# Two layers of a token transformer on one core: dense expert units in halves, loops written out, another prologue of the dense stage, no unread matmuls ahead of the expert tiles

## The chip, the cores and the metric

The kernel runs on one core of a Trainium2 chip. The metric is the device time of one execution in microseconds (us); lower is better. Engines: PE (TensorE, matmuls; PEld is its weight load), DVE (VectorE), ACT (ScalarE), POOL (GpSimd) and SP (SyncE, which issues DMAs).

## What is computed

64 images of 128×128 pixels become 64 tokens each (4096 tokens of 64 channels) by a Haar transform and a bilinear resize. Layer 0 is a causal linear attention, then a softmax attention with 4 heads over 2 key heads, then a mixture of experts. Layer 1 is a differential attention with gates, then a second mixture of experts. The part of the reference around which most of the change lies is the first mixture, computed densely: each of its 8 experts (hidden size 170) is applied to each token, with a weight that is zero for all but two of them.

```python
x = x + y @ wo.T
flat = _rmsnorm(x, ln2_w).reshape(-1, Cx)
probs = jax.nn.softmax(flat @ router_w.T, axis=-1)
tp, ti = jax.lax.top_k(probs, TOPK)
tp = tp / (jnp.sum(tp, axis=-1, keepdims=True) + 1e-09)
weights = jnp.sum(tp[..., None] * jax.nn.one_hot(ti, NE, dtype=flat.dtype), axis=1)
for e in range(NE):
    hh = jax.nn.silu(flat @ w1[e].T) * (flat @ w3[e].T)
    out = out + weights[:, e:e + 1] * (hh @ w2[e].T)
```

## The kernel before

Tokens lie in 32 tiles of 128, in 8 groups of four tiles (512 tokens). Every engine's program is written by hand with semaphores; a stage is one block, and between two stages all engines meet at a barrier. The stages are: tokens, b (linear attention), c (softmax attention), dense (first mixture), e (differential attention), g (gates), route, experts (second mixture). Nothing reorders what is written: the order of the loops in the program of an engine is the order in which it issues.

Stage c (from line 656) works on 16 units of two tiles. DVE does `softmax(n+1)`, for every second unit the key and query pieces of a later group, `combine(n)`, `add(n-1)`. `add` (lines 845, 848) writes X2 and then H. POOL only clears semaphores.

The dense stage (`dense`, line 1448) holds the rows of the 8 experts' up weights in 11 blocks (eight of 128 rows, two of 126, one of 84). A slot is one block for one group, so 88 slots. `up` (lines 1506, 1507) does four matmuls of 512 columns (high and low fp16 part of two weights) into one PSUM bank for the silu and one for the factor. The same function spreads the routing weight of the block's expert over its rows, a matmul with a 16-row selector SEL0 (line 1515). ACT takes the silu (line 1737), DVE the product (`gate`, line 1671) and on even blocks the routing weight (`weigh`); on odd blocks ACT copies the spread weight and POOL multiplies (line 1792). `down` (lines 1530, 1534) adds a pair of blocks into the two halves of the partitions of one bank, three slots late; `fold` adds the halves and turns the result. The router (RMS, `turn` line 1559, logits line 1565, softmax, two maxima, `weights` line 1575) works for pairs of groups: that of pair 0 ahead of the loop, that of pair p+1 between the slots of pair p.

```python
for s in range(NS + LAG):
    ...
        if p + 1 < NP:
            if at in (7, 9):
                turn(p + 1, (at - 7) // 2)
            if at == 11:
                logits(p + 1)
            if at in (18, 20):
                weights(p + 1, (at - 18) // 2)
```

In the stage of the experts (`experts`, line 1239) SP loads tiles of 256 tokens (line 1294). PE turns a tile (line 1353), does 22 up matmuls (lines 1365, 1366) and 24 down (line 1380), for 40 tiles. Ahead of the first tile PE issues `BURST` = 16 matmuls (line 1388) whose result nothing reads.

Stages b, e and g run their groups in hardware loops (`Fori`), in which semaphore counts depend on the loop's register; `wait_apart` (line 432) takes such counts into registers and puts a wait that is always met ahead of the real ones.

## Time and profile before

| what | value |
| --- | --- |
| median of three runs | 1010.13 us (1004.42 to 1010.34) |
| the profiled execution, its own time | 1006.75 us |
| span of its instructions | 1004.9 us |
| PE busy | 775.2 us (77%) |
| DVE, ACT, POOL busy | 591.3, 402.1, 344.6 us |
| mean granted clock of PE | 0.859 |

A granted clock of 1.00 is 2.4 GHz, 0.50 is 1.2 GHz. A window's row gives its length, then for each engine the busy time and the number of instructions. A row of the timeline gives start and duration, the engine, the source line, what is written and read, the shape, and in brackets how long the engine stood idle before and what ended that. Matmuls overlap, so their rate is read from the distance of their starts, not from their durations. The rows are further below.

### The profile page before, as it was taken

How to read it: one execution, taken by the hardware profiler on the slowest of the kernel's cores; microseconds unless marked ns; L12 is line 12 of the kernel's file. 1: busy time of each engine (PE TensorE's matmuls, PEld its weight loads, DVE VectorE, ACT ScalarE, POOL GpSimd, SP SyncE). 2: the span in 40 equal slices, each digit the busy share in tenths (PEclk: the TensorE clock that was granted, in tenths of full speed). 3: DMA queues.
4: the chain of work that ended last, by engine and by line, in shares of the span. 5: the costliest groups of instructions: out<-in, count | busy, mean ns of one | idle time of the engine just before them, and what ended most of it. 6: DMA issues, size and time to landing. Idle time of an engine off the chain costs nothing. (4 is left out here: it accounts for less than half of the span.)

```text
span 1004.9 us, 18688 instructions
## 1 busy us (share of the span) xinstructions
PE 775.2 (77%) x6201; PEld 528.8 (53%) x6201; DVE 591.3 (59%) x1294; ACT 402.1 (40%) x719; POOL 344.6 (34%) x297
## 2 busy tenths in 40 slices
PE   6927389948898999937999967724206999999991
PEld 5516236633333333325777745513204999999991
DVE  2365846636666664565999974474633555555553
ACT  0332224425455544444777744321122333333330
POOL 4020500003232322341666670057772333333331
PEclk9869589958899989977999998755557999999996
DMA  9310033300000000004444530030161110110106
GB/s 272 88 48 6 1 45 46 38 1 1 1 0 1 1 1 1 0 8 64 63 69 62 72 43 1 0 127 27 38 204 31 27 28 24 27 29 24 27 15 131
DMA packets 134721, 42.44 MB, mean 42 GB/s; under 512 B 119022, under 2 KB 130414, under 8 KB 134638
## 3 DMA queue, kind: packets, MB, share of 16 engines
q1 hardware_dynamic: 123950, 34.29, 17.9%
q0 software_dynamic: 4608, 4.79, 1.4%
q10 hardware_dynamic: 6096, 2.47, 1.0%
q8 instruction: 42, 0.69, 0.3%
q14 instruction: 25, 0.20, 0.1%
HBM read 22.05 MB, written 7.96 MB: 30 GB/s over the span
## 5 line engine op out<-in xcount | busy, mean ns | idle before, releaser
L1320 POOL DMA_INDIRECT outs<-x_yg,x_yid x80 | 76.8, 960 | 152.5 <-DVE x_yg L1421 140.3
L1380 PE MATMUL PS<-w,x_hid 128*128 x960 | 126.0, 270 | 0.6 <-DVE x_xs L1410 0.6
L1334 ACT ACTIVATE x_sil<-PS 128x512 f32<-128x512 f32 x120 | 71.7, 597 | 131.7 <-PE PS L1366 131.5
L1380 PEld LDWEIGHTS PS<-w,x_hid 128*128 128x128 f32 x960 | 119.4, 191 | 4.4 <-issue 0.8
L1792 POOL TENSOR_TENSOR d_hwo<-d_tq,d_wb 128x512 f32<-128x512 f32 (+1 forms) x40 | 52.0, 1299 | 154.2 <-ACT d_wb L1745 100.4
L1365 PE MATMUL PS<-x_xs,whi 128*128 128x256 f16 x440 | 103.1, 274 | 1.0 <-DVE x_xs L1410 1.0
L1671 DVE TENSOR_TENSOR d_tq<-d_sil,PS 128x512 f32<-128x512 f32 (+2 forms) x88 | 60.4, 686 | 72.4 <-ACT d_sil L1737 63.5
L1366 PE MATMUL PS<-x_xs,wlo 128*128 128x256 f16 x440 | 102.7, 273 | 0.0
L1429 DVE TENSOR_TENSOR x_hid<-x_sil,PS 128x512 f32<-128x512 f32 x80 | 55.1, 688 | 67.2 <-ACT x_sil L1334 67.1
L1737 ACT ACTIVATE d_sil<-PS 128x512 f32<-128x512 f32 (+2 forms) x88 | 52.6, 598 | 87.8 <-PE PS L1507 87.8
L1117 POOL DMA_INDIRECT rows<-ROW,r_pos x64 | 66.6, 1041 | 26.4 <-issue 18.6
L1506 PE MATMUL PS<-d_xs,whi 128*128 128x512 f16 (+2 forms) x176 | 71.5, 406 | 0.1
L1507 PE MATMUL PS<-d_xs,wlo 128*128 128x512 f16 (+2 forms) x176 | 69.9, 397 | 0.0
L1530 PE MATMUL PS<-d_hwe,w 128*64 128x512 f32 (+2 forms) x96 | 53.8, 646 | 0.0
L1901 PE MATMUL PS<-KB,e_q 64*64 64x256 f32 x544 | 44.9, 403 | 9.0 <-DMA KB<-e_kq 6.6
L1365 PEld LDWEIGHTS PS<-x_xs,whi 128*128 x440 | 47.2, 107 | 8.0 <-issue 1.3
L1506 PEld LDWEIGHTS PS<-d_xs,whi 128*128 128x128 f16 (+2 forms) x176 | 19.3, 110 | 57.1 <-issue 24.5
L1954 DVE TENSOR_REDUCE e_mx<-PS 128x8 f32<-128x512 f32 x66 | 42.2, 681 | 11.7 <-PE PS L1901 11.7
L2021 ACT ACTIVATE e_eT<-PS 128x512 f32<-128x512 f32 x64 | 34.9, 595 | 35.4 <-PE PS L1907 35.4
L1534 PE MATMUL PS<-d_hwo,w 128*64 128x512 f32 (+1 forms) x80 | 45.4, 653 | 0.0
L1366 PEld LDWEIGHTS PS<-x_xs,wlo 128*128 x440 | 43.0, 98 | 3.6
L2009 ACT ACTIVATE e_sc<-e_sc 128x512 f32<-128x512 f32 x66 | 39.6, 640 | 10.9 <-DVE e_sc L1957 10.5
(309 smaller groups left out, 1598.5 us busy)
## 6 DMA issues: line engine op xcount, KB each, us to landing
KB<-in_w SPq DMA_DIRECT2D x8, 704.0 KB, 5.2
KB<-e_kq SPq DMA_DIRECT2D x72, 64.0 KB, 2.8
VBE<-e_vs SPq DMA_DIRECT2D x36, 128.0 KB, 3.7
IM<-in_x SPq DMA_DIRECT2D x8, 512.0 KB, 10.9
x_xt<-rows SPq DMA_DIRECT2D x41, 66.0 KB, 2.0
KB<-c_kq SPq DMA_DIRECT2D x64, 32.0 KB, 2.1
KB<-outs SPq DMA_DIRECT2D x8, 256.0 KB, 5.0
w<-in_w SPq DMA_DIRECT2D x1, 1536.0 KB, 7.8
```

The source lines that it names most:

```text
L1117: nc.gpsimd.indirect_dma_start(out=rows_dram, out_offset=bass.IndirectOffsetOnAxis(ap=pos[:, i, t:t + 1], axis=0), in_=ROW[:, i, t, :], in ...
L1320: nc.gpsimd.indirect_dma_start(out=out_dram, out_offset=bass.IndirectOffsetOnAxis(ap=yid[:, a, b:b + 1], axis=0), in_=yg[:, a, b, :], in_o ...
L1334: nc.scalar.activation(sil[:, q % PAIRS], PS[:, 2 * (q % PAIRS), :], ACT.Silu, scale=1.0 / WSCALE).then_inc(sil_ok, 1)
L1365: nc.tensor.matmul(o, whi[:, bass.ds(at, P)], xs[:, n % UN], start=True, stop=False)
L1366: last = nc.tensor.matmul(o, wlo[:, bass.ds(at, P)], xs[:, n % UN], start=False, stop=True)
L1380: last = nc.tensor.matmul(PS[:, outputs(n), b * C:(b + 1) * C], hid_t[0:rows, q % PAIRS, v * ETOK + b * P:v * ETOK + (b + 1) * P], w2[0:ro ...
L1429: last = nc.vector.tensor_tensor(hid_t[:, w], sil[:, w], PS[:, 2 * w + 1, :], ALU.mult)
L1506: nc.tensor.matmul(PS[0:rows, bank, :], WHI0[:, col:col + rows], xs[:, g // 2 % 2, tok], start=True, stop=False)
L1507: nc.tensor.matmul(PS[0:rows, bank, :], WLO0[:, col:col + rows], xs[:, g // 2 % 2, tok], start=False, stop=True).then_inc(ok, 1)
L1530: last = nc.tensor.matmul(PS[0:C, OUT, :], W20[0:rows, 2 * m, :], hwe[0:rows, (g * NEV + m) % 3], start=(m == 0), stop=(m == NEV - 1))
L1671: tt(tq[0:rows, s % 3], sil[0:rows, s % 2], PS[0:rows, 2 + s % 2, :], ALU.mult).then_inc(t_ok, 1)
L1737: nc.scalar.activation(sil[0:rows, s % 2], PS[0:rows, s % 2, :], ACT.Silu, scale=1.0 / WSCALE).then_inc(sil_ok, 1)
```

## The change

1. The hardware loops of b, e and g are written out; counts are constants, and the extra wait of `wait_apart` is gone.
2. In stage c, POOL squares X2 unit by unit, DVE takes the mean square (`mean_square`), POOL the power and the scaling, for 28 of the 32 tiles. The remaining four (`FEATURES_LEFT`) follow at the start of the dense stage.
3. The dense stage works on units of two blocks (v = 0 and 1), six to a group, the sixth with one block. Banks, and the semaphores for the silu and the factor, are kept apart by v. The two blocks' routing weights are spread by two matmuls in a row, on the rows 0 to 15 and 64 to 79 (SEL0 and the turned weights hold a copy there), between the ups of v = 0 and v = 1. `down` comes two units late.
4. All eight groups are turned ahead of the loop, and logits (in fp16, with the router's weight in two parts), maxima and softmax are done for halves of 16 tiles. The second half's maxima (`first`, `second`, `pair`), shares and weights come in the units 1 to 8 on DVE; its weights are turned in groups 2 and 3. The two exponentials on ACT come ahead of the loop.
5. The 16 matmuls ahead of the first expert tile are gone.

```diff
 
         def wait_apart(eng, *waits):
-
-
-            counts = [eng.snap(eng.to_reg(n)) for n in waits[1::2]]
-            eng.wait_ge(consts_ok, 1)
-            for what, n in zip(waits[0::2], counts):
+            for what, n in zip(waits[0::2], waits[1::2]):
                 eng.wait_ge(what, n)
 
...
                     pe.sem_inc(h_ok, STREAMS)
-                    with pe.Fori(0, NG // NB) as it:
+                    for it in range(NG // NB):
...
+                    def mean_square(n):
+
+                        m = ssq[:, n * UT:(n + 1) * UT]
+                        dve.wait_ge(sqr_ok, n + 1)
+                        nc.vector.tensor_reduce(m, sqr[:, n % 2], op=ALU.add, axis=AX.X).then_inc(ssq_ok, 1)
+                        dve.wait_ge(ssq_ok, n + 1)
+                        nc.vector.tensor_scalar(m, m, 1.0 / C, RMS_EPS, ALU.mult, ALU.add).then_inc(var_ok, 1)
+
                     nc.vector.tensor_copy(CB[:], over(k("causal"), UT * NH0)).then_inc(mask_ok, 1)
                     nc.vector.tensor_copy(IB[:], ident).then_inc(mask_ok, 1)
                     for g in range(2):
...
                         if n >= 1:
                             add(n - 1)
+                        if n >= 2:
+                            mean_square(n - 2)
                     add(NU - 1)
 
                 @block.gpsimd
                 def _(pool):
+
+                    def square(n):
+
+                        x2 = X2[:, n * UT:(n + 1) * UT]
+                        pool.wait_ge(x2_ok, n + 1)
+                        if n >= 2:
+                            pool.wait_ge(ssq_ok, n - 1)
+                        nc.gpsimd.tensor_tensor(sqr[:, n % 2], x2, x2, ALU.mult).then_inc(sqr_ok, 1)
+
+                    def scale(n):
+
+                        part = slice(n * UT, (n + 1) * UT)
+                        pool.wait_ge(var_ok, n + 1)
+                        nc.gpsimd.tensor_tensor(rstd[:, part], ssq[:, part], NHALF[:, 0:UT], ALU.pow).then_inc(rstd_ok, 1)
+                        pool.wait_ge(rstd_ok, n + 1)
+                        pool.wait_ge(h_ok, n + 1)
+                        nc.gpsimd.tensor_tensor(X2[:, part], X2[:, part], bc(rstd[:, part], C), ALU.mult).then_inc(f_ok, 1)
+
                     clear_behind()
+                    for n in range(NU - FEATURES_LEFT // UT):
+                        square(n)
+                        if n >= 1:
+                            scale(n - 1)
+                    scale(NU - FEATURES_LEFT // UT - 1)
...
             U, LAG, UN = len(units), 2, 8
             PAIRS = 3
             PRIME = 2
-            BURST = 16
             OUT_BANK, TURN_BANK = 6, 7
             rows_dram, out_dram = XD, YD
             with ExitStack() as ctx:
@@ -1383,9 +1417,6 @@
                         if u == U - 1:
                             last.then_inc(y_mm, 1)
 
-
-                    for _ in range(BURST):
-                        nc.tensor.matmul(PS[:, 2, :], whi[:, 0:P], whi[:, 0:512], start=True, stop=True)
                     for n in range(AHEAD):
                         turn(n)
...
                 def _(pe):
-                    def up(s):
-                        g, j = divmod(s, NB0)
+                    def up(u, v, j, i):
+                        g = u // UG
                         at, rows = BLOCKS0[j]
-                        tok = slice(g % 2 * GTOK, (g % 2 + 1) * GTOK)
-                        if j == 0:
+                        if u == 0 and v == 0:
+
+                            pe.wait_ge(xs_ok, NG)
+                        if v == 0 and u % UG == 0:
                             pe.wait_ge(xs_ok, g + 1)
-                        if s >= 2:
-                            pe.wait_ge(t_ok, s - 1)
-                        for bank, col, ok in ((s % 2, at, up1_mm), (2 + s % 2, ALL0 + at, up3_mm)):
-                            nc.tensor.matmul(PS[0:rows, bank, :], WHI0[:, col:col + rows], xs[:, g // 2 % 2, tok], start=True, stop=False)
-                            nc.tensor.matmul(PS[0:rows, bank, :], WLO0[:, col:col + rows], xs[:, g // 2 % 2, tok],
+                        for bank, col, free, ok in ((v, at, sil_ok[v], up1_mm[v]), (2 + v, ALL0 + at, t_ok[v], up3_mm[v])):
+                            if i >= 1:
+                                pe.wait_ge(free, i)
+                            nc.tensor.matmul(PS[0:rows, bank, :], WHI0[:, col:col + rows], xs[:, tok[g]], start=True, stop=False)
+                            nc.tensor.matmul(PS[0:rows, bank, :], WLO0[:, col:col + rows], xs[:, tok[g]],
                                              start=False, stop=True).then_inc(ok, 1)
-                        if j == 0:
+
+                    def spread(u):
+
+                        g = u // UG
+                        if u % UG == 0:
                             pe.wait_ge(wT_ok, g + 1)
-                        if s >= 2 and (s - 2) % NB0 % 2 == 0:
-                            pe.wait_ge(hwe_ok, evens(s - 2) + 1)
-                        elif s >= 2:
-                            pe.wait_ge(wb_ok, odds(s - 2) + 1)
-                        nc.tensor.matmul(PS[0:rows, 4 + s % 2, :], SEL0[:, at:at + rows], wT[:, g // 2 % 2, tok], start=True, stop=True)\
-                            .then_inc(wb_mm, 1)
...
+                    def turn(g):
+                        if g >= 4:
+                            pe.wait_ge(xs_ok, g - 3)
+                        if (g + 1) * GT > NT - FL:
+                            pe.wait_ge(f_ok, 4)
                         for t in range(GT):
-                            last = nc.tensor.transpose(PS[0:C, MISC, t * P:(t + 1) * P], X2[:, p * PT + hf * GT + t], ident)
+                            last = nc.tensor.transpose(PS[0:C, g % 4, t * P:(t + 1) * P], X2[:, g * GT + t], ident)
                         last.then_inc(zT_mm, 1)
...
-                    for s in range(NS + LAG):
-                        p, at = in_pair(s)
-                        if s < NS:
-                            up(s)
-                        if at == 4 and p > 0:
-                            fold(2 * p - 1)
-                        if at == 15:
-                            fold(2 * p)
-                        if p + 1 < NP:
-                            if at in (7, 9):
-                                turn(p + 1, (at - 7) // 2)
-                            if at == 11:
-                                logits(p + 1)
-                            if at in (18, 20):
-                                weights(p + 1, (at - 18) // 2)
-                        if s >= LAG:
-                            down(s - LAG)
+                    for g in range(HG, NG):
+                        turn(g)
+                    logits(1)
+                    for g in range(HG):
+                        weights(g)
+                    for u in range(NU + LAG):
+                        g, at = divmod(u, UG)
+                        if u < NU:
+                            for v, j, i in blocks(u):
+                                up(u, v, j, i)
+                                if v == 0:
+                                    spread(u)
+                        if u >= LAG:
+                            down(u - LAG)
+                        if at == 3 and 1 <= g < NG:
+                            fold(g - 1)
+                        if at in (4, 5) and g in (2, 3):
+                            weights(HG + 2 * (g - 2) + at - 4)
                     fold(NG - 1)
 
...
-                        tt(hwe[0:rows, i % 3], tq[0:rows, s % 3], PS[0:rows, 4 + s % 2, :], ALU.mult).then_inc(hwe_ok, 1)
+                    def low(g):
+                        dve.wait_ge(hi_ok, g + 1)
+                        tt(xs[C:P, tok[g]], PS[0:C, g % 4, :], xs[0:C, tok[g]], ALU.subtract).then_inc(xs_ok, 1)
+
...
-                                low(p + 1, (at - 9) // 2)
+                    nc.vector.memset(wh[:], 0.0).then_inc(zero_ok, 1)
+                    dve.wait_ge(zero_ok, 1)
+                    router_weights()
+                    last_mean_square()
+                    for g in range(HG):
+                        low(g)
+                    shift(0)
+                    first(0)
+                    for g in range(HG, HG + 2):
+                        low(g)
+                    second(0)
+                    for g in range(HG + 2, NG):
+                        low(g)
+                    pair(0)
+                    dve.wait_ge(exp_ok, 1)
+                    share(0)
+                    norm(0)
+                    parts(0)
+                    shift(1)
+                    for u in range(NU):
+                        g, at = divmod(u, UG)
+                        for v, j, i in blocks(u):
+                            gate(v, j, i)
+                            if v == 0:
+                                weigh(j, u)
+                        if u == 1:
+                            first(1)
+                        if u == 2:
+                            second(1)
+                        if u == 4:
+                            pair(1)
+                        if u == 6:
+                            dve.wait_ge(exp_ok, 2)
+                            share(1)
+                        if u == 7:
+                            norm(1)
+                        if u == 8:
+                            parts(1)
+                        if at == 4 and g >= 1:
+                            add(g - 1)
                     add(NG - 1)
...
+                    def silu(v, j, i):
+                        rows = BLOCKS0[j][1]
+                        act.wait_ge(up1_mm[v], i + 1)
+                        if i >= 1:
+                            act.wait_ge(t_ok[v], i)
+                        nc.scalar.activation(sil[0:rows, v], PS[0:rows, v, :], ACT.Silu, scale=1.0 / WSCALE).then_inc(sil_ok[v], 1)
+
```

Where the order of PE changes in the dense loop: these are the rows of PE for one pair of blocks before, from a block's ups to the downs and the next ups (x is the turned tokens, SEL the selector, w the down weights).

```order
L1506 MATMUL PS<-d_xs,whi 128x512 [waits d_t_ok]
L1507 MATMUL PS<-d_xs,wlo 128x512
L1506 MATMUL PS<-d_xs,whi 128x512
L1507 MATMUL PS<-d_xs,wlo 128x512
L1515 MATMUL PS<-d_wT,SEL 128x512 [waits d_hwe_ok]
L1530 MATMUL PS<-d_hwe,w_0 64x512 [waits d_hwo_ok,d_hwe_ok]
L1534 MATMUL PS<-d_hwo,w_0 64x512
L1506 MATMUL PS<-d_xs,whi 128x512 [waits d_t_ok]
```

And for one unit after, from the second bank of its first block to its downs:

```order
L1539 MATMUL PS<-d_xs,whi 128x512 [waits d_t_ok0]
L1540 MATMUL PS<-d_xs,wlo 128x512
L1557 MATMUL PS<-d_wT,SEL 128x512 [waits d_wb_ok,d_hwe_ok,d_wT_ok]
L1557 MATMUL PS<-d_wT,SEL 128x512
L1539 MATMUL PS<-d_xs,whi 128x512 [waits d_sil_ok1]
L1540 MATMUL PS<-d_xs,wlo 128x512
L1539 MATMUL PS<-d_xs,whi 128x512 [waits d_t_ok1]
L1540 MATMUL PS<-d_xs,wlo 128x512
L1572 MATMUL PS<-d_hwe,w_0 64x512 [waits d_hwo_ok,d_hwe_ok]
L1572 MATMUL PS<-d_hwo,w_0 64x512
```

Two SEL matmuls now stand in a row between the two blocks' ups, and the up of each bank has a wait of its own.

At the start of the expert tiles PE has these rows before; a semaphore may carry the name that an earlier stage gave it.

```order
L1141 UNCONDITIONAL_BRANCH
L1338 UNCONDITIONAL_BRANCH [waits barrier_Pool_Activation_PE_DVE_SP_release]
L1388 MATMUL PS<-whi 128x512 x16
L1353 MATMUL PS<-KC,x_xt 64x128 [waits c_ln_rstd_ok]
L1353 MATMUL PS<-KC,x_xt 64x128
L1342 TENSOR_LOAD EXI
L1342 ISA x2
L1365 ISA [waits b_ul_ok]
L1365 MATMUL PS<-x_xs,whi 128x256
```

And after:

```order
L1176 UNCONDITIONAL_BRANCH
L1372 UNCONDITIONAL_BRANCH [waits barrier_Pool_Activation_PE_DVE_SP_release]
L1387 MATMUL PS<-KC,x_xt 64x128 [waits c_vb_in1]
L1387 MATMUL PS<-KC,x_xt 64x128
L1376 TENSOR_LOAD EXI
L1376 ISA x2
L1399 ISA [waits c_ln_zT_ok]
L1399 MATMUL PS<-x_xs,whi 128x256
```

The 16 rows of line 1388 are gone, the turn is the first instruction of the stage, and it waits for the first tile's load.

DVE in stage c has these rows before, over the end of a unit and the next softmax (c_rs and c_y belong to `combine`, the two additions to `add`):

```order
L835 RECIPROCAL c_rs<-PS 128x8 [waits c_av_mm]
L839 TENSOR_TENSOR c_y<-PS,c_rs 128x128 [waits c_yT_mm,c_rs_ok]
L845 TENSOR_TENSOR X<-X,PS 128x128 [waits c_o_mm]
L848 TENSOR_TENSOR H<-H,X 128x128 [waits c_x2_ok]
L827 TENSOR_REDUCE c_mx<-PS 128x8 [waits c_sc_mm]
L829 TENSOR_TENSOR c_sc<-PS,c_mx 128x512 [waits c_mx_ok]
```

And after:

```order
L836 RECIPROCAL c_rs<-PS 128x8 [waits c_av_mm]
L840 TENSOR_TENSOR c_y<-PS,c_rs 128x128 [waits c_yT_mm,c_rs_ok]
L846 TENSOR_TENSOR X<-X,PS 128x128 [waits c_o_mm]
L849 TENSOR_TENSOR H<-H,X 128x128 [waits c_x2_ok]
L855 TENSOR_REDUCE c_ssq<-c_sqr 128x2 [waits c_sqr_ok]
L857 TENSOR_SCALAR c_ssq<-c_ssq 128x2 [waits c_ssq_ok]
L828 TENSOR_REDUCE c_mx<-PS 128x8 [waits c_sc_mm]
L830 TENSOR_TENSOR c_sc<-PS,c_mx 128x512 [waits c_mx_ok]
```

The mean square of an earlier unit stands between the addition to H and the softmax.

## Rows read from the trace of the kernel before

**Rows 1.** Windows of the dense stage: length, busy (instructions) by engine, clock, DMA share, GB/s.

```profile
210.60:229.60 19.00, 6.75 (x32) 5.20 (x32) 7.84 (x28) 3.88 (x7) 1.64 (x1) 0.50 0.00 1
229.60:233.10 3.50, 3.50 (x9) 0.96 (x9) 0.79 (x2) 3.02 (x5) 0.00 (x0) 0.51 0.00 0
229.60:280.40 50.80, 48.12 (x189) 16.89 (x188) 32.05 (x63) 27.56 (x45) 14.72 (x11) 0.90 0.00 1
280.40:329.30 48.90, 46.38 (x205) 17.19 (x204) 32.74 (x65) 26.13 (x44) 14.71 (x11) 1.00 0.00 1
329.30:382.60 53.30, 51.04 (x204) 18.13 (x202) 32.65 (x65) 26.14 (x44) 14.72 (x11) 0.90 0.00 1
...
404.10:425.50 21.40, 21.40 (x89) 7.11 (x89) 11.89 (x19) 9.81 (x17) 6.35 (x5) 1.00 0.00 0
425.50:429.70 4.20, 2.92 (x16) 1.34 (x14) 0.77 (x2) 0.60 (x1) 0.00 (x0) 1.00 0.00 0
```

**Rows 2.** Windows of stages c and e, the same columns.

```profile
123.80:210.20 86.40, 77.39 (x672) 45.25 (x672) 48.71 (x114) 30.79 (x64) 0.00 (x0) 0.90 0.32 38
447.30:604.90 157.60, 136.29 (x1968) 99.16 (x1968) 128.12 (x247) 100.11 (x185) 95.49 (x74) 0.95 0.43 60
```

**Rows 3.** Timeline, first expert tile: start, us, engine, line, operation, count, idle before.

```profile
760.04 6.32 PE L1388 MATMUL PS<-whi 128*128 128x512 f16 x16 [40.20 <-PEq L1141]
...
760.76 7.28 SPq L1294 DMA_DIRECT2D x_xt<-rows  x7
...
766.19 0.38 PE L1353 MATMUL PS<-KC,x_xt 128*64 128x128 f32 x2
...
767.59 0.28 PE L1365 MATMUL PS<-x_xs,whi 128*128 128x256 f16 x1 [1.01 <-DVE x_xs L1410]
```

**Rows 4.** Page, DMA issues: KB each, us from issue to landing.

```profile
x_xt<-rows SPq DMA_DIRECT2D x41, 66.0 KB, 2.0
```

**Rows 5.** Windows of the expert tiles, columns as in the first group.

```profile
760.00:765.50 5.50, 5.46 (x13) 1.96 (x14) 0.00 (x0) 0.00 (x0) 0.00 (x0) 0.50 0.23 47
...
771.20:801.20 30.00, 30.00 (x269) 28.14 (x270) 15.89 (x39) 11.13 (x23) 9.59 (x10) 1.00 0.09 23
```

**Rows 6.** Timeline of PE in the loop, weights of the next pair.

```profile
270.56 0.59 PE L1575 MATMUL PS<-IDH,d_wh 128*16 128x128 f16 x4 [1.71 <-DVE d_wh L1662]
```

**Rows 7.** Timeline of PE in a group without routing.

```profile
397.16 0.38 PE L1506 MATMUL PS<-d_xs,whi 128*128 128x512 f16 x1
397.37 0.38 PE L1507 MATMUL PS<-d_xs,wlo 128*128 128x512 f16 x1
397.68 0.39 PE L1515 MATMUL PS<-d_wT,SEL 16*128 16x512 f16 x1
...
399.36 0.64 PE L1530 MATMUL PS<-d_hwe,w 128*64 128x512 f32 x1
399.37 0.64 PE L1534 MATMUL PS<-d_hwo,w 128*64 128x512 f32 x1
...
400.37 0.43 PE L1506 MATMUL PS<-d_xs,whi 128*126 128x512 f16 x1
```

**Rows 8.** Timeline of stage c, an add of DVE and a yT copy of ACT.

```profile
165.89 0.29 DVE L848 TENSOR_TENSOR H<-H,X 128x128 f32<-128x128 f32 x1
...
166.10 0.68 DVE L827 TENSOR_REDUCE c_mx<-PS 128x8 f32<-128x512 f32 x1
...
168.58 0.38 ACT L891 ACTIVATE c_yT<-PS 64x256 f32<-64x256 f32 x1 [0.41 <-PE PS L777]
```

**Rows 9.** Line 1616: duration ns min/median/max, first and last start.

```profile
L1616 DVE TENSOR_SCALAR d_ssq<-d_ssq x4: 171/794/921, 211.9 to 333.2; 128x8 f32<-128x8 f32 x4
```

**Rows 10.** Line 1635, the same columns.

```profile
L1635 DVE TENSOR_TENSOR d_w<-d_prob,d_m x8: 224/226/1266, 223.6 to 367.9; 128x64 f32<-128x64 f32 x8
```

**Rows 11.** Lines of POOL by form: busy us, mean ns, idle before.

```profile
L2048 POOL TENSOR_TENSOR e_sq<-e_O 128x256 f32 x32 | 19.6, 614 | 4.8 <-POOL e_O L2046 4.1
...
L1109 POOL TENSOR_TENSOR r_rstd<-r_ssq,NHALF 128x4 f32<-128x4 f32 x2 | 2.0, 1008 | 51.2 <-DVE r_ssq L963 51.2
```

More of the change, by code:

```diff
@@ L192, in build @@
         W20 = tile(top, "w2_0", [P, NB0, C])
[L193 removed]
+        SEL0 = tile(top, "SEL0", [C + 2 * NE, ALL0], F16)
         W1C = (2 * (HID1 // P) + 1) * P
@@ L601, in _ @@
                 def _(act):
-                    with act.Fori(0, NG // NB) as it:
+                    for it in range(NG // NB):
                         for g in range(NB):
@@ L613, in _ @@
                     pe.sem_inc(h_ok, STREAMS)
-                    with pe.Fori(0, NG // NB) as it:
+                    for it in range(NG // NB):
                         def project(g):
@@ new lines, in spread @@
+                        if ahead(u, 1) >= 1:
+                            pe.wait_ge(wb_ok, ahead(u, 1))
+                        for v, j, i in blocks(u):
+                            at, rows = BLOCKS0[j]
+                            k0 = v * LEFT
+                            last = nc.tensor.matmul(PS[0:rows, 4 + v, :], SEL0[k0:k0 + 2 * NE, at:at + rows], wT[k0:k0 + 2 * NE, tok[g]],
+                                                    start=True, stop=True)
+                        last.then_inc(wb_mm, 1)
@@ L1532, in down @@
-                        if j % 2 == 1:
+                        pe.wait_ge(hwe_ok, u + 1)
+                        for v, j, i in blocks(u):
+                            if v == 1:
+                                pe.wait_ge(hwo_ok, i + 1)
+                        for v, j, i in blocks(u):
                             rows = BLOCKS0[j][1]
-                            last = nc.tensor.matmul(PS[C:P, OUT, :], W20[0:rows, j, :], hwo[0:rows, (g * NOD + m) % 3],
-                                                    start=(m == 0), stop=(m == NOD - 1))
+                            last = nc.tensor.matmul(PS[v * C:(v + 1) * C, OUT, :], W20[0:rows, j, :], (hwe, hwo)[v][0:rows, i % 3],
+                                                    start=(m == 0), stop=(j >= NB0 - 2))
@@ L1568, in weights, with logits @@
-                    def weights(p, hf):
-                        pe.wait_ge(wh_ok, p + 1)
-                        if hf == 1:
-                            pe.wait_ge(wT_ok, 2 * p + 1)
-                        elif p > 0:
-                            pe.wait_ge(h_ok, 2 * p - 1)
+                    def logits(h):
+                        pe.wait_ge(rw_ok, 4)
+                        for g in range(h * HG, (h + 1) * HG):
+                            pe.wait_ge(xs_ok, g + 1)
+                            for t in range(g * GT, (g + 1) * GT):
+                                for k2 in range(2):
+                                    last = nc.tensor.matmul(PS[:, 4 + h, (t - h * HT) * NE:(t - h * HT + 1) * NE], xs[:, t * P:(t + 1) * P], rw[:, k2],
+                                                            start=(k2 == 0), stop=(k2 == 1))
+                        last.then_inc(lg_mm, 1)
@@ new lines, in first, with second @@
+                    def first(h):
+                        step(stt(out=w[:, h], in0=sh[:, h], scalar=0.0, in1=over(k("first"), HT), op0=ALU.is_equal, op1=ALU.mult))
+                        step(red(wm[:, h], w[:, h], op=ALU.max, axis=AX.X))
+                        step(tt(one1[:, h], w[:, h], bc(wm[:, h], NE), ALU.is_equal))
+                    def second(h):
+                        step(stt(out=sh2[:, h], in0=one1[:, h], scalar=-1e30, in1=sh[:, h], op0=ALU.mult, op1=ALU.add))
+                        step(red(m2[:, h], sh2[:, h], op=ALU.max, axis=AX.X))
+                        step(tt(w[:, h], sh2[:, h], bc(m2[:, h], NE), ALU.is_equal))
+                        step(tt(w[:, h], w[:, h], over(k("first"), HT), ALU.mult))
@@ L1866, in _ @@
                     values(0)
-                    with sp.Fori(0, NG // 2) as it:
+                    for it in range(NG // 2):
                         for hf in range(2):
@@ L1927, in _ @@
                         scores(1, u)
-                    with pe.Fori(0, NT // TB) as it:
+                    for it in range(NT // TB):
                         for t in range(TB):
@@ L1981, in _ @@
                     softmax(0, 0)
-                    with dve.Fori(0, NT // TB) as it:
+                    for it in range(NT // TB):
                         for t in range(TB):
@@ L2014, in _ @@
                     exps(0, 0)
-                    with act.Fori(0, NT // TB) as it:
+                    for it in range(NT // TB):
                         for t in range(TB):
@@ L2037, in _ @@
                     clear_behind()
-                    with pool.Fori(0, NT // TB) as it:
+                    for it in range(NT // TB):
                         for t in range(TB):
@@ L2068, in _ @@
                 def _(dve):
-                    with dve.Fori(0, NG // NB) as it:
+                    for it in range(NG // NB):
                         def normalise(g):
@@ L2090, in _ @@
                 def _(act):
-                    with act.Fori(0, NG // NB) as it:
+                    for it in range(NG // NB):
                         for g in range(NB):
@@ L2104, in _ @@
                     pe.sem_inc(h_ok, STREAMS)
-                    with pe.Fori(0, NG // NB) as it:
+                    for it in range(NG // NB):
                         def gates(g):
```

371 lines of the change are left out of this document (160 added, 211 removed).

## The prediction

> **What bounds the kernel now.** I read the windows by stage first, then the timeline inside each stage that the change touches, then single lines. The kernel is a chain of stages behind barriers; each has its own limit and length, and only what shortens a stage counts. In the dense stage TensorE is the bound: from the first up matmul at 229.6 us on it is busy nearly all the time, while DVE stands at 32 of 50 us, ACT at 27, POOL at 15 [rows 1]. The four pairs of groups follow each other: 50.8, 48.9 and 53.3 us, and for the last pair, whose second group takes 21.4 us, 42.9 [rows 1]. The first three carry the routing of the next pair, the last carries none. In the softmax attention (stage c) no engine is full: PE is at 77.4 of 86.4 us, DVE at 48.7, POOL does nothing [rows 2]; a ring of waits sets its length. In stage e DVE works 128 of 157.6 us [rows 2]. At the start of the expert tiles PE runs the unread matmuls, at half clock, while the first tile's load is under way [rows 3 to 5].
>
> **Dense loop: the routing.** The loop from 229.6 to 429.7 us is 200.1 us. Eight groups at 21.44 (half of 42.9, rounded) are 171.5. The last window of 4.2 us is the tail, the half clock of the first 3.5 us (0.51) loses 1.7, and the first pair lacks two downs, about 1.9 [rows 1]; together 4.0. So 24.6 us are left for turns, logits, folds and weights between the units, and the waits before them. One such place: the weights at 270.56 stand behind 1.71 us of waiting for DVE [rows 6]; the clock's dips in pairs 0 and 2 (0.90, where pair 1 has 1.00) belong to the 24.6 too [rows 1]. The change leaves in the loop only the weights of half 1: four sets at 0.45 to 0.6 us [rows 6], about 1.9, and their waits, which I estimate at 0.9 in all. 24.6 − 2.8 = **−21.8**. Bounds: −24.6 if nothing is left; −15 if at each of the six places in the loop where DVE routes half 1 PE stands for 1.1 us, two thirds of the wait of rows 6.
>
> **Dense loop: the units.** A steady pair of blocks goes: ups 0.21 to 0.22 us apart, a SEL matmul 0.31 after the last up since its weight load waits, two downs started 0.01 apart, and the next up 1.01 after them [rows 7]. So a matmul whose load waits costs about 0.095 more. Before, a pair has ten 512-column matmuls beside the downs, and five waits. After, it has eight ups, the two SEL matmuls in different row halves (counted as one, because the two downs in different column halves start together), and six waits: −0.216 + 0.095 = −0.12. Five units a group do so; the sixth, single, gains only a wait: 5 × −0.12 + 0.095 = −0.51, times 8 = **−4.1**. Bounds: −8 if the added waits hide behind the matmuls (40 × 0.216 = 8.6); +4.5 if the SEL matmuls run one behind the other (8.6 given back). DVE has two gates and a weigh of 0.69 us (the time of ops on 512 columns, as in rows 8) in a unit of 3.4 us, and a block's bank is asked for again one unit later, so the round trip of up, silu, gate (0.4 + 0.6 + 0.7) is in time.
>
> **Dense prologue.** Now 19.0 us at clock 0.50 [rows 1]. After: eight turns instead of two, with their copies and subtractions, the routing of 16 tiles instead of 8 and two more sets of weights; but the RMS of 28 of the 32 tiles is gone from here and the logits are in fp16. While PE turns the second half, DVE routes the first. My count of that chain ends at 18.7 us; I take **0**. Bounds −3 and +4.
>
> **Stage c.** DVE gets a reduce and a tensor_scalar in 14 of the 16 units, between the H add and the next softmax, which now follows it at once (165.89 and 166.10) [rows 8]. The reduce of 128×128 I put at 0.29, the H add's time on that shape, the tensor_scalar at 0.17 [rows 8, 9]; less overlap, 0.41 a unit. The ring is softmax, exp, yT copy, project, add. In the units with key pieces ACT stands 0.41 us before the yT copy [rows 8], which takes the whole edit; in the others it doesn't. Five full units of the others and three of the last: 8 × 0.41 = **+3.3**. Bounds: 0, and 14 × 0.41 = +5.7. POOL's square and scale (half of 0.61 each) and pow (under 1.01, the time for twice the columns) [rows 11] come to 1.6 us in units of 3.6 and more, on an engine that did nothing here; they are hidden.
>
> A rule speaks against this edit. The trace shows that DVE can wait: a tensor_scalar of 0.17 us takes up to 0.92 [rows 9], a two-input op of 0.22 up to 1.27 [rows 10], in the loop where POOL works. The Trainium skill, "SBUF — State Buffer", section "Who interferes with whom", says that a DVE instruction with two SBUF inputs contends with a GpSimd instruction that reads SBUF, and that whichever issues first blocks the other. By it POOL's square, released by the X add, meets the H add, whose inputs both lie in SBUF: if POOL wins, 14 × 0.31 = +4.3 on the sum. I leave it out of the sum, since the H add follows the X add on the same engine with nothing between, while POOL has first to see the semaphore.
>
> **Loops written out.** PE's groups of matmuls in stages b and g (two and three per group of tokens, eight groups) lose a register count and an extra wait: 40 × 0.095 [rows 7] = 3.8 if all lie on the path; half, **−2**. In e DVE's own work holds the pace [rows 2]: 0. Bounds −5 and +5 (more code to bring in).
>
> **The unread matmuls.** They start at 760.04 and last 6.32 us [rows 3]; the clock is 0.50 until 765.5 and 1.00 after [rows 5]. The first tile's load is issued at 760.76 and lands 2.0 us later [rows 3, 4], but the turn waits for PE until 766.19, and the first up is at 767.59 [rows 3]. Without them the turn starts near 762.9, 3.3 us earlier; the 22 ups of the first tile then run at half clock, about 0.1 us more each, 2.2, of which the wait for the first silu hides some 0.9. −3.3 + 1.3 = **−2**. Bounds −3.4 and +1.5.
>
> **Sum.** −21.8 − 4.1 + 0 + 3.3 − 2 − 2 = −26.6. Against the profiled execution, 1006.75 us, this gives 980.2; against the median of the runs, 1010.13, it gives 983.5. I say **981**.
>
> **Rivals.**
> 1. DVE is narrower than I count. In c the H add loses to POOL and no unit has slack: +5.7 + 4.3 instead of +3.3; in the dense loop the routing of half 1 waits behind POOL's products: −15 instead of −21.8. 981 + 6.7 + 6.8 = 994.5. For it: 1.27 instead of 0.22 [rows 10]. Against: DVE is free a third of each loop window [rows 1].
> 2. More goes than I count: prologue −3, units −8, loops −5, so 981 − 3 − 3.9 − 3 = 971. For it: each term stands at its near end only for want of a row. Against: all three have to.
> 3. The SEL pair doesn't run concurrently, so the change of the units doesn't do what it says: +8.6, 990. For it: no row shows matmuls of two row halves with 16 rows each.
> 4. Slower than before: the clock stays at half in the expert tiles, from the first up near 764 us. A window of 30 us at clock 1.00 holds 269 matmuls [rows 5], at 48 a tile (22 ups, 2 turns, 24 of the downs) 5.6 tiles of 5.4 us. A tile at half clock costs 5.4 more. After five tiles the gain is gone; with eight the time is 981 + 43 = 1024. For it: in rows 5 the clock came only 5.5 us into gapless work, and the first tiles have gaps. The Trainium skill, "TensorE: Matmul & The Clock Gate", section "HAM oscillation — how this bites in real kernels", shows matmul bursts with waits between them falling back to half clock each time; by this rule the first tiles would stay cold. Against: in the dense stage the clock rose 3.5 us after the first up, without such help [rows 1].
>
> **Chances.** Forecast (974 to 987) 0.53; rival 1 0.15; rival 2 0.12; rival 3 0.14; rival 4 0.04; elsewhere 0.02. The range of 969 to 996 holds the first four but for their ends, and by the unknown bounds no less. A measurement of this kernel can tell about 1% from no change, so faster means below 1000: the first four, nearly whole, 0.92. Same is rival 1 at its worst or rival 4 with three to five tiles, 0.04; slower is rival 4 beyond, or what I don't see, 0.04.
>
> **What would show it.** Right: eight dense groups alike at 20.7 to 21.1 us, no clock dip after the rise, the two SEL matmuls started within 0.02 us, a prologue of 16 to 23 us, stage c at 88 to 92, the first expert down about 2 us earlier after its stage's start. Wrong: groups longer than 21.4, c over 95, or ups of the second and third expert tiles at 0.22 us instead of 0.11.

## The result and the profile after

The changed kernel takes 963.89 us (median of four runs, 963.63 to 976.37) against 1010.24 before (four runs, 1004.42 to 1010.82); the ratio is 0.9584 with a 95% interval of 0.9500 to 0.9668. The direction was right. The size was not: 981 was predicted, with a range of 969 to 996, and 46 us went instead of 27 to 29. The time lies below the range and below every rival's.

Two stages ahead of the change differ from execution to execution of any of these kernels: the tokens (50 to 54 us) and stage b (25 to 35 us, see the end). So the stages are compared one by one. This table has them from their first to their last instruction, in the two profiled executions; the last column is the prediction's term.

| stage | before | after | difference | predicted |
| --- | --- | --- | --- | --- |
| b | 26.0 | 25.4 | −0.6 | −2 with e and g |
| c | 86.4 | 87.9 | +1.5 | +3.3 |
| dense, ahead of the first up | 19.1 | 17.2 | −1.9 | 0 |
| dense, from the first up | 199.9 | 162.2 | −37.7 | −25.9 |
| e | 157.6 | 157.0 | −0.5 | 0 |
| g | 47.2 | 44.0 | −3.2 | with b |
| end of route to end | 243.6 | 241.4 | −2.3 | −2 |

The page of the changed kernel: its span and the busy time of each engine.

```profile
span 962.3 us, 17630 instructions
...
PE 743.5 (77%) x6185; PEld 515.8 (54%) x6185; DVE 581.9 (60%) x1267; ACT 382.8 (40%) x698; POOL 363.2 (38%) x338
```

Its windows, columns as in [rows 1]: stage c, the dense prologue, five stretches of the dense groups, and the tail.

```profile
123.10:211.10 88.00, 77.91 (x672) 45.68 (x672) 53.42 (x142) 30.18 (x64) 22.40 (x42) 0.87 0.31 37
211.40:228.70 17.30, 11.23 (x112) 9.00 (x113) 13.63 (x38) 6.39 (x13) 2.23 (x3) 0.60 0.00 1
228.70:247.10 18.40, 17.84 (x75) 5.35 (x74) 15.02 (x26) 10.85 (x19) 6.34 (x5) 0.96 0.00 1
247.10:266.90 19.80, 19.73 (x88) 6.48 (x87) 17.30 (x29) 9.55 (x17) 6.33 (x5) 1.00 0.01 1
266.90:308.00 41.10, 40.31 (x188) 13.82 (x187) 23.41 (x37) 20.54 (x37) 12.65 (x10) 1.00 0.00 1
308.00:327.70 19.70, 19.70 (x89) 6.51 (x86) 11.39 (x19) 10.02 (x18) 6.32 (x5) 1.00 0.00 1
...
367.10:386.70 19.60, 19.60 (x89) 6.64 (x89) 11.53 (x19) 9.55 (x17) 6.31 (x5) 1.00 0.01 1
386.70:390.80 4.10, 2.94 (x16) 1.33 (x12) 0.83 (x2) 0.60 (x1) 0.00 (x0) 1.00 0.00 0
```

The dense stage's windows answer to [rows 1]. Before, the first pairs took 50.8, 48.9 and 53.3 us; after, the groups go 18.4, 19.8, then 41.1 for the two that hold the weights of the second half, and then 19.7 each (a steady group: nothing of the router in it). The clock is 1.00 from the second group on: the dips of 0.90 are gone. The prologue now has 0.60 instead of 0.50, because the clock was full for a while in it.

A steady unit on PE (start, duration), with the weight load of its SEL pair (PEld), which answers to [rows 7]:

```profile
314.56 0.39 PE L1539 MATMUL PS<-d_xs,whi 128*128 128x512 f16 x1
314.79 0.38 PE L1540 MATMUL PS<-d_xs,wlo 128*128 128x512 f16 x1
315.01 0.38 PE L1539 MATMUL PS<-d_xs,whi 128*128 128x512 f16 x1
315.22 0.38 PE L1540 MATMUL PS<-d_xs,wlo 128*128 128x512 f16 x1
315.53 0.09 PEld L1557 LDWEIGHTS PS<-d_wT,SEL 16*128 16x128 f16 x2 [0.42 <-issue]
315.53 0.39 PE L1557 MATMUL PS<-d_wT,SEL 16*128 16x512 f16 x2
315.86 0.39 PE L1539 MATMUL PS<-d_xs,whi 128*128 128x512 f16 x1
...
316.51 0.38 PE L1540 MATMUL PS<-d_xs,wlo 128*128 128x512 f16 x1
316.82 0.64 PE L1572 MATMUL PS<-d_hwe,w 128*64 128x512 f32 x1
...
317.83 0.39 PE L1539 MATMUL PS<-d_xs,whi 128*128 128x512 f16 x1
```

The unit lasts 317.83 − 314.56 = 3.27 us. The two SEL matmuls are one row with x2 and a duration of 0.39, so they run together. The third up, 315.01, waits for another semaphore than the first, and yet it stands 0.22 after the second. Only three distances in the unit are longer than that and not a down's: to SEL (0.31), from SEL (0.33), to the downs (0.31).

### The profile page after: what moved, and what is told of

Its sections match the earlier page's. It is cut to its first block and busy times, and to the rows that moved or that the text cites. A ratio compares the mean times of both kernels' runs of the same rounds, so it can differ in the third digit from the quotient of the medians.

```text
span 962.3 us, 17630 instructions
## 1 busy us (share of the span) xinstructions
PE 743.5 (77%) x6185; PEld 515.8 (54%) x6185; DVE 581.9 (60%) x1267; ACT 382.8 (40%) x698; POOL 363.2 (38%) x338
## 5 line engine op out<-in xcount | busy, mean ns | idle before, releaser
L1152 POOL DMA_INDIRECT rows<-ROW,r_pos x64 | 68.6, 1072 | 26.4 <-issue 18.6
L1539 PE MATMUL PS<-d_xs,whi 128*128 128x512 f16 (+2 forms) x176 | 68.6, 390 | 0.4 <-DVE d_tq L1717 0.4
L1540 PE MATMUL PS<-d_xs,wlo 128*128 128x512 f16 (+2 forms) x176 | 67.0, 381 | 0.0
L1572 PE MATMUL PS<-d_hwe,w 128*64 128x512 f32 (+2 forms) x96 | 51.0, 616 | 0.0
L1387 PE MATMUL PS<-KC,x_xt 128*64 128x128 f32 x82 | 16.2, 280 | 45.1 <-DMA x_xt<-rows 45.1
L1400 PEld LDWEIGHTS PS<-x_xs,wlo 128*128 x440 | 43.5, 99 | 4.0
L2101 POOL TENSOR_TENSOR e_O<-e_ta 128x256 f32<-128x256 f32 x32 | 23.2, 726 | 57.6 <-DVE e_ta L2024 57.6
```

Of the source, the lines that this page charges most:

```text
L1152: nc.gpsimd.indirect_dma_start(out=rows_dram, out_offset=bass.IndirectOffsetOnAxis(ap=pos[:, i, t:t + 1], axis=0), in_=ROW[:, i, t, :], in ...
L1400: last = nc.tensor.matmul(o, wlo[:, bass.ds(at, P)], xs[:, n % UN], start=False, stop=True)
L1539: nc.tensor.matmul(PS[0:rows, bank, :], WHI0[:, col:col + rows], xs[:, tok[g]], start=True, stop=False)
L1540: nc.tensor.matmul(PS[0:rows, bank, :], WLO0[:, col:col + rows], xs[:, tok[g]], start=False, stop=True).then_inc(ok, 1)
L1572: last = nc.tensor.matmul(PS[v * C:(v + 1) * C, OUT, :], W20[0:rows, j, :], (hwe, hwo)[v][0:rows, i % 3], start=(m == 0), stop=(j >= NB0 - 2))
```

## The experiments

The quoted paragraphs are what was expected before each run.

**Does a wait cost, or the change of shape?** The prediction charged 0.095 us to every weight load with a wait. The unit above says otherwise. Two kernels tell the two theories apart. The first adds waits that are always met:

```diff
+                            pe.wait_ge(xs_ok, g + 1)
                             nc.tensor.matmul(PS[0:rows, bank, :], WLO0[:, col:col + rows], xs[:, tok[g]],
                                              start=False, stop=True).then_inc(ok, 1)
```

> The changed kernel with a wait that is always met ahead of each second up matmul of a pair (four more waits in a unit, 176 in all). Theory A (the prediction's): a waiting weight load costs 0.095 us, so 176 x 0.095 = 16.7 us more, a steady group 19.68 + 22 x 0.095 = 21.8 us, ups 0.31 apart. Theory B (a wait that is met costs nothing, what costs is the change of the tile's shape): nothing, a steady group 19.7, ups 0.22 apart.

Measured: dense stage 179.35 us (179.36 in the changed kernel), steady group 19.68, in all 966.27. Its PE in a unit:

```profile
315.16 0.39 PE L1539 MATMUL PS<-d_xs,whi 128*128 128x512 f16 x1
315.39 0.38 PE L1541 MATMUL PS<-d_xs,wlo 128*128 128x512 f16 x1
315.61 0.38 PE L1539 MATMUL PS<-d_xs,whi 128*128 128x512 f16 x1
315.82 0.38 PE L1541 MATMUL PS<-d_xs,wlo 128*128 128x512 f16 x1
```

Each of these ups now carries a wait, and they are 0.21 to 0.23 apart. Theory A falls, for waits that are met.

The second leaves the waits of the kernel before and gives SEL the full shape, by rows of zeros:

```diff
-        SEL0 = tile(top, "SEL0", [2 * NE, ALL0], F16)
+        SEL0 = tile(top, "SEL0", [P, ALL0], F16)
...
-                wh = tile(ctx, "d_wh", [P, PT, 2, NE], F16)
-                wT = tile(ctx, "d_wT", [2 * NE, 2, PT * P], F16)
+                wh = tile(ctx, "d_wh", [P, PT, P], F16)
+                wT = tile(ctx, "d_wT", [P, 2, PT * P], F16)
...
+                    step(nc.vector.memset(wh[:], 0.0))
```

> The kernel before with SEL and the turned weights padded by zeros to 128 rows, so that SEL is of the full shape; the waits stay. Theory A (the wait costs): SEL still 0.31 after the last up, steady group 21.4, no change. Theory B (the change of shape costs): SEL 0.22 after the last up and the next up 0.22 after SEL; per pair 0.095 x 3 = 0.29, a group about 1.6 us shorter, 19.9; the loop 13 us shorter.

Measured: 992.98 us, ratio to the kernel before 0.9851 (0.9809 to 0.9893); dense stage 202.7 against 219.0, last whole group 19.8 against 21.4. PE and its weight loads (PEld), from the last up of one block to the downs:

```profile
386.75 0.38 PE L1507 MATMUL PS<-d_xs,wlo 128*128 128x512 f16 x1
386.75 0.10 PEld L1515 LDWEIGHTS PS<-d_wT,SEL 128*128 128x128 f16 x1
386.96 0.38 PE L1515 MATMUL PS<-d_wT,SEL 128*128 128x512 f16 x1
...
387.18 0.38 PE L1506 MATMUL PS<-d_xs,whi 128*126 128x512 f16 x1
...
388.04 0.38 PE L1515 MATMUL PS<-d_wT,SEL 128*126 128x512 f16 x1
...
388.35 0.64 PE L1530 MATMUL PS<-d_hwe,w 128*64 128x512 f32 x1
```

SEL now starts 0.21 after the last up and the next up 0.22 after SEL, though SEL and that up still wait for semaphores. The load of SEL's weights runs at 386.75, while the matmul of 386.75 runs, one matmul ahead of its own. The downs, with 64 columns, still come 0.31 after SEL. So what costs 0.095 us at SEL is the change of shape, not the wait.

How far "shape" reaches, rows of the expert tiles show, in the kernel before already:

```profile
778.27 0.27 PE L1366 MATMUL PS<-x_xs,wlo 128*128 128x256 f16 x1
778.38 0.38 PE L1353 MATMUL PS<-KC,x_xt 128*64 128x128 f32 x2
778.60 1.00 PE L1380 MATMUL PS<-w,x_hid 128*128 x8
779.44 0.27 PE L1365 MATMUL PS<-x_xs,whi 128*128 128x256 f16 x1
...
780.31 0.56 PE L1380 MATMUL PS<-w,x_hid 128*128 x4
780.80 0.66 PE L1380 MATMUL PS<-w,x_hid 42*128 x4
781.38 0.28 PE L1365 MATMUL PS<-x_xs,whi 128*128 128x256 f16 x1
```

Eight downs of 128 rows take 0.84 us to the next up; four of 128 and four of 42 rows take 1.07. No wait stands between the four and the four, and the first of 42 rows starts 0.205 us after the last of 128, where 0.112 is usual (40 of 40 times in this trace). So another number of rows costs about as much without a wait. Another number of columns need not: a turn with 64 columns starts 0.11 after an up, as another up would, and in the run above the up of 126 columns (387.18) stands 0.22 after a SEL of 128. The downs of the dense stage have 64 columns, 32-bit data, two halves of the partitions and a wait; which of these makes their 0.31 no run took apart.

The Trainium skill, "TensorE: Matmul & The Clock Gate", section "The mechanism", says that a load is pulled ahead of running matmuls if it goes to another row group or to the background buffer. The trace agrees for loads of one shape, which run one matmul ahead (386.75); which buffer they go to it doesn't show. The load of a 16-row SEL starts only with its own matmul (315.53 in the changed kernel); its rows are among the 128 of the ups, so it goes to no other row group. Why it isn't pulled ahead stays open.

**Do the two SEL matmuls run together because they lie in two row halves?**

```diff
-                            k0 = v * LEFT
+                            k0 = 0
```

> The changed kernel with both SEL matmuls of a unit on the rows 0 to 15. If two row halves let them run together: the second SEL starts 0.22 to 0.31 us after the first, 40 x 0.22 to 0.31 = 9 to 12 us more, a steady group 20.8 to 21.2. If they run one behind the other anyway: no change.

Measured: 976.35 us, dense stage 190.9, steady group 20.74. PE around the SEL pair of a unit (x2 in one row):

```profile
327.13 0.60 PE L1557 MATMUL PS<-d_wT,SEL 16*128 16x512 f16 x2
327.66 0.39 PE L1539 MATMUL PS<-d_xs,whi 128*128 128x512 f16 x1
```

The pair takes 0.53 from its start to the next up, 0.33 in the changed kernel; five such pairs are the group's 1.06. So the row halves bring the 0.21 of one matmul. That 16 rows in each half are enough for it was what no row of before showed. (The other 3 us of this stage lie in its first group, 22.7 us instead of 18.3, which had a granted clock of 0.76 instead of 0.96.)

**One change of shape fewer.** If the shape is what costs, SEL belongs next to the downs:

```diff
                             for v, j, i in blocks(u):
                                 up(u, v, j, i)
-                                if v == 0:
-                                    spread(u)
+                            spread(u)
```

> The changed kernel with the two SEL matmuls of a unit moved behind both blocks' ups, next to the downs. If each change of the tile's shape costs 0.095 us, a unit has one fewer: up, SEL 0.31, down 0.31, and no SEL to up. A unit 3.17 instead of 3.27, a group 19.1 instead of 19.68, 4.6 us less in all, 959. If the later SEL comes too late for DVE's or POOL's product: groups longer than 19.7.

Measured: steady groups 19.11 us, as expected; but the dense stage is 177.9, only 1.4 less where 4.6 was expected, and the total of 965.88 can't be told from the changed kernel's. Of what is missing, 1.2 us lie in the first group (19.5 instead of 18.3), which had a granted clock of 0.90 instead of 0.96. A unit's end on PE:

```profile
309.12 0.38 PE L1540 MATMUL PS<-d_xs,wlo 128*128 128x512 f16 x1
309.43 0.39 PE L1557 MATMUL PS<-d_wT,SEL 16*128 16x512 f16 x2
309.75 0.64 PE L1572 MATMUL PS<-d_hwe,w 128*64 128x512 f32 x1
...
310.76 0.39 PE L1539 MATMUL PS<-d_xs,whi 128*128 128x512 f16 x1
```

Up, SEL, downs at 0.31 and 0.32: one of the three long distances is gone. The groups that hold the second half's weights kept 20.5, because the weights wait for the addition to H that frees their bank:

```profile
298.50 0.39 PE L1615 MATMUL PS<-IDH,d_wh 128*80 128x128 f16 x4 [0.85 <-DVE H L1729]
```

So they were moved one unit further from the fold:

```diff
-                        if at in (4, 5) and g in (2, 3):
-                            weights(HG + 2 * (g - 2) + at - 4)
+                        if at == 5 and g in (2, 3):
+                            weights(HG + 2 * (g - 2))
+                        if at == 0 and g in (3, 4):
+                            weights(HG + 2 * (g - 3) + 1)
```

> SEL next to the downs, and the second half's weights one unit further from the fold whose bank they share (behind unit 5 and behind unit 0 of the next group). Steady groups 19.1 as with SEL moved alone; the groups with weights, 20.5 there, come to 20.0 if their wait for the addition to H (0.39 us a time) is what is left. Dense stage 176.5 to 177.5 instead of 179.4. In the total 2 to 3 us, about what the runs can just tell.

> The changed kernel once more on the same chip, as the partner of the run before it: dense stage 179.4 us; total about 964, and 976 in executions in which stage b runs at half clock throughout (34.3 instead of 25.4 us, as three profiles of other kernels showed).

Measured side by side: 960.57 us (ratio 0.9513, 0.9471 to 0.9554) and 965.05 (0.9578, 0.9526 to 0.9629); the dense stage 175.7 against 179.5, the groups with weights 19.3 to 19.6 against 20.5 and 20.6. In the stage the gain of 3.8 us, of both moves together, is plain. In the total the two intervals against the kernel before overlap, but of the six runs each, the slowest with the moves (963.05) is below the fastest without (963.77): about 0.5% less.

**The loops alone**, in the kernel before:

```diff
-            counts = [eng.snap(eng.to_reg(n)) for n in waits[1::2]]
-            eng.wait_ge(consts_ok, 1)
-            for what, n in zip(waits[0::2], counts):
+            for what, n in zip(waits[0::2], waits[1::2]):
                 eng.wait_ge(what, n)
...
-                    with pe.Fori(0, NG // NB) as it:
+                    for it in range(NG // NB):
```

> The kernel before with only the loops of b, e and g written out. By the two traces: b 25.35 us (before 25.97), g 44.0 (47.2), e 157.0 (157.6), dense unchanged at 219.0; together about -4.3, so about 1006 against 1010.2. By the prediction's term (-2): g 46.2, b 25. If instruction fetch hurts: e above 158.

Measured: 1006.58 us, ratio 0.9970 (0.9937 to 1.0004), so the total alone doesn't show a gain. Stage g takes 43.0 and e 156.3; b 26.7. Over all profiled kernels, the three with hardware loops have g at 45.3 to 47.2 and e at 157.6 to 159.1, the nine with loops written out g at 42.8 to 44.5 and e at 156.3 to 158.0. Means: −2.6 and −1.3; in g the two forms don't overlap, in e they do. One group of g, from DVE's gating product to the next, in the kernel before:

```profile
619.09 1.23 DVE L2079 TENSOR_TENSOR g_og<-g_sg,g_og 128x1024 f32<-128x1024 f32 x1 [2.58 <-ACT g_og L2099]
...
624.37 1.23 DVE L2079 TENSOR_TENSOR g_og<-g_sg,g_og 128x1024 f32<-128x1024 f32 x1 [3.72 <-ACT g_og L2099]
```

and in the changed one:

```profile
578.98 1.22 DVE L2134 TENSOR_TENSOR g_og<-g_sg,g_og 128x1024 f32<-128x1024 f32 x1 [2.39 <-ACT g_og L2154]
...
584.06 1.23 DVE L2134 TENSOR_TENSOR g_og<-g_sg,g_og 128x1024 f32<-128x1024 f32 x1 [3.53 <-ACT g_og L2154]
```

5.28 us against 5.08. That this is the extra step of PE's waits is likely and not shown: no run took the loops and the extra wait apart. Neither g nor e is longer with its loops written out, so the longer code shows no price there.

**The unread matmuls.** Put back into the changed kernel (16 matmuls ahead of `turn`), and taken out of the one before:

```diff
-                    for _ in range(BURST):
-                        nc.tensor.matmul(PS[:, 2, :], whi[:, 0:P], whi[:, 0:512], start=True, stop=True)
```

> The changed kernel with the 16 unread matmuls back. My theory: they hold the first turn for about 4 us and give the clock back early; from the end of the route stage to the end 243.6 us as before, so about +2.3 on 963.9. The rival by which the clock suffers without them would have the experts shorter with them: below 241.4 us from the end of the route stage.

> The kernel before without the 16 unread matmuls, nothing else. From the end of the route stage to the end 241.4 us instead of 243.6, first up 6.4 us after the route stage's end instead of 9.4; total about -2.2. The rival (clock stays low): expert tiles two and later at 0.22 us an up, 5 us or more slower for each.

In the totals neither shows (967.89 with them, 965.52 to 975.09, against 963.89; in the kernel before 1010.25 without them, ratio 1.0014, 0.9974 to 1.0053). From the end of the route stage to the last instruction of the experts, the four profiles with these matmuls took 242.1 to 243.6 us, the eight without 240.7 to 241.9: 1.3 us less in the mean (0.7 in the pair of the changed kernel, 2.0 in that of the kernel before). The start of the experts in the changed kernel:

```profile
720.45 3.88 SPq L1328 DMA_DIRECT2D x_xt<-rows  x4
...
722.58 0.64 PE L1387 MATMUL PS<-KC,x_xt 128*64 128x128 f32 x2 [45.09 <-DMA x_xt<-rows]
...
724.22 0.39 PE L1399 MATMUL PS<-x_xs,whi 128*128 128x256 f16 x1 [1.01 <-DVE x_xs L1441]
```

Its clock, before and after it rose:

```profile
722.50:728.40 5.90, 4.81 (x22) 3.26 (x23) 1.52 (x3) 2.64 (x5) 0.00 (x0) 0.50 0.29 57
728.40:735.00 6.60, 6.60 (x62) 6.19 (x61) 3.59 (x8) 3.08 (x6) 0.43 (x1) 1.00 0.12 23
```

The turn starts when its load has landed, 2.1 us after the issue, and the first up stands 6.4 us after the end of the route stage (717.8) instead of 9.4. Over the profiles it stands 8.1 to 9.4 us after it with the unread matmuls and 6.2 to 6.5 without, 2.2 earlier in the mean. The first tile's ups go at half clock; of the 2.2 us 1.3 are left. The clock was full 5.8 us after PE's first instruction, much as with the unread matmuls (5.5). The rival of an engine that stays cold is out.

**The RMS back in one place**, all 32 tiles at the start of the dense stage (`FEATURES_LEFT` = 32, no `mean_square` in stage c):

> The changed kernel with the RMS of all 32 tiles at the start of the dense stage. Stage c goes back to about 86.4 us (now 87.9; the prediction's term of 3.3 would have it at 84.6). The dense prologue grows from 17.3 us by POOL's square (4.5), the reduce (2.3), the power (5.4) and the product (4.5): about 33 us. Total about +14, 978.

Measured: 987.61 us in the median of only two runs, 981.77 (the profiled one) and 993.45; dense prologue 32.9 as expected, stage c 87.0. The move out of the prologue is worth 15.7 us there. What it costs in c: 87.7 to 88.5 in the seven kernels with it, 85.3 to 87.2 in the four of the old form and 87.0 here, so 1.2 (against this kernel) to 2.1 us (the difference of the two means).

## Why the prediction was wrong

1. *Dense loop, the units*: this step failed. It took the distance of 0.31 us [rows 7] for the price of a wait, and wrote "eight ups ... and six waits: −0.216 + 0.095 = −0.12", −4.1 for the loop, with −8 as the near bound. The price belongs to the change of shape, of which a unit has one fewer, not one more: −0.216 − 0.095 = −0.31. A pair of 128-row blocks took 3.58 before, the unit takes 3.27. The steady group went from 21.44 to 19.68, and 8 × −1.76 = −14.1; five units are −1.55 of the −1.76, and the rest lies at the fold, whose turns now stand behind downs instead of a SEL, and at the blocks of 126 columns. That is 10 of the 12 us by which the loop was missed, and it lay outside the bound, which had a case in which the added waits cost nothing, but none in which the change of shape is what costs. [rows 7] could not tell the two apart: SEL at 397.68 and the downs at 399.36, the late starts that it shows, have both a wait and another shape than the matmul before them. The downs of 42 rows in the expert tiles of the same trace could have, for there the shape changes without a wait.
2. *Dense loop, the routing*: right in kind and nearly in size. In the loop now 162.2 − 8 × 19.68 = 4.8 us are beyond the steady groups. 3.0 of that is the edge (the prediction's 4.0 with a half-clock start of 0.7 instead of 1.7), and 1.8 are the weights: groups three and four are 0.9 longer each. So 22.8 went where 21.8 was said. That it was waits and PE work, more than the clock, the kernel with SEL padded to 128 rows shows: its first and second pairs have no dip and are still 45.4 and 46.3 us long, against 39.6 for two steady groups (the start at half clock, 2.6 us long, is in the first).
3. *Dense prologue*: 0 predicted, −1.9 measured, within the bounds. PE was at full clock for 3.4 us of it (the window's 0.60, 0.50 before); which step of DVE's chain was counted too long was not traced.
4. *Stage c*: +3.3 predicted, 1.2 to 2.1 measured. The reduce and the tensor_scalar are there with the durations that were used:

```profile
160.29 0.29 DVE L849 TENSOR_TENSOR H<-H,X 128x128 f32<-128x128 f32 x1
160.34 0.50 POOL L885 TENSOR_TENSOR c_sqr<-X 128x128 f32<-128x128 f32 x1 [2.30 <-DVE X L846]
...
160.50 0.28 DVE L855 TENSOR_REDUCE c_ssq<-c_sqr 128x2 f32<-128x128 f32 x1
...
160.81 0.17 DVE L857 TENSOR_SCALAR c_ssq<-c_ssq 128x2 f32<-128x2 f32 x1
160.89 0.68 DVE L828 TENSOR_REDUCE c_mx<-PS 128x8 f32<-128x512 f32 x1
```

   From the H add's start to the softmax's it is 0.60 instead of 0.21 [rows 8]: 0.39 a unit, where 0.41 was charged. So the price was right and the number of units that pay it too high: the 1.2 to 2.1 us are 3 to 5 of them, not 8. The two-input rule came out as the sum had it: the H add keeps 0.29 us, in all 16 units, and POOL's square, which starts 0.05 later, is the longer one (0.50 in all 14, half of 0.61 was expected). The Trainium skill, "SBUF — State Buffer", section "Who interferes with whom", says that the order of issue decides who blocks; this agrees, though no run has the two in the other order. Which units have the slack was not tried.
5. *Loops*: −2 predicted, −4.5 by the means over the kernels (b 0.6, e 1.3, g 2.6), within the bounds. Only g's part is clear of the spread; b's 0.6 is lost in stages of 25.3 to 34.6 us. If e's part is real, e was not fully held by DVE.
6. *Unread matmuls*: −2 predicted, −1.3 by the means: the first up came 2.2 earlier, not 3.3.
7. *The rivals*: the second (more goes than I count) is the one that came, by a larger amount and another way. The third is refuted by the run with both SEL matmuls on the same rows, the fourth by the clock of the expert tiles, the first by the H add and by the 1.8 us that the weights cost in the loop.

Sum of the means over all profiled kernels: dense −39.8 (219.3 in three of the old form, 179.5 in four of the new), c +2.1, loops −4.5, unread matmuls −1.3, in all −43.5; the two spans differ by 42.6. The medians of the runs differ by 46.4; the profiled execution of the kernel before was 3.5 us below its median, that of the changed kernel at it.

## What to carry to other kernels

Before a gap between matmuls is put down to a wait, look for an instruction with a wait and no change of shape, and for one with a change of shape and no wait, in other stages of the trace too. Keep matmuls of one number of rows in a row, put odd shapes side by side, or pad a short contraction with zeros to full rows: the padding alone was worth 16 us here. A router's small chains belong in one place with other work beside them, not between the units of a loop that PE sets.

## What the runs showed of the hardware that was not expected

- The first weight load with another number of rows isn't overlapped with the matmul before it: between 128 and 16 rows 0.31 us from start to start instead of 0.216, between 128 and 42 rows 0.205 instead of 0.112. A turn of 64 columns after an up of 128 shows no such gap. A wait that is met costs nothing measurable on a load that has the shape of the one before (176 more waits: 179.35 us instead of 179.36).
- Stage b, which no experiment but the loops touched, takes 25.3 to 34.6 us by the clock that it is granted. These are the windows of the same 208 matmuls (some records are missing in the first), in the run with the unread matmuls back and in the changed kernel:

```profile
77.60:112.00 34.40, 29.63 (x206) 24.86 (x202) 14.75 (x25) 6.97 (x16) 0.39 (x2) 0.55 0.05 17
```

```profile
74.20:99.70 25.50, 20.34 (x208) 16.37 (x208) 14.44 (x24) 6.97 (x16) 0.39 (x2) 0.93 0.07 23
```

  At 0.55 it takes 34.3 us, at 0.93 it takes 25.4. The three profiles with a b of 34 us have a tokens stage of 53.1 to 53.6 us, but three others with 53.4 to 53.9 have a b of 26.4 to 27.1, and with 50 to 51 us b takes 25.3 to 28.5. So a difference of ten microseconds between two totals of these kernels can come from ahead of every edit; what decides it wasn't tried.
